# Second buffer for the token rows, GpSimd's scatters and VectorE's post-processing moved, and the last batch's steps at slots 0 to 7

**Profile.** The page is one execution under the profiler, slowest core; times in us unless marked ns, Lnnn a source line. Parts: engine busy times, 40 slices in busy tenths (PEclk is TensorE's granted clock), DMA queues, the critical chain, the costliest instruction groups (busy, mean ns, idle before and its releaser), DMA issues.

```text
span 367.1 us, 6188 instructions
## 1 busy us (share of the span) xinstructions
PE 293.0 (80%) x1803; PEld 172.2 (47%) x1803; DVE 197.8 (54%) x662; ACT 188.6 (51%) x309; POOL 142.5 (39%) x183
## 2 busy tenths in 40 slices
PE   4698699969998999799971996899691599999500
PEld 2453343333533334335421321189580599999500
DVE  7888159964399813296715450157560344545253
ACT  2255479935785564588960685444331235555200
POOL 6206035520335207534275037005456234454533
PEclk9999999956998558899996899699997589999955
DMA  4200720200110101100111001220112233210072
GB/s 102 87 0 2 136 79 0 78 2 0 40 38 1 41 0 44 36 19 2 39 53 46 0 25 39 58 54 18 48 53 73 60 76 81 68 38 38 36 265 78
DMA packets 19927, 17.93 MB, mean 49 GB/s; under 512 B 4232, under 2 KB 16584, under 8 KB 19896
## 3 DMA queue, kind: packets, MB, share of 16 engines
q1 hardware_dynamic: 16232, 12.80, 13.0%
q0 software_dynamic: 2272, 4.72, 3.6%
q10 hardware_dynamic: 1392, 0.02, 0.2%
HBM read 10.75 MB, written 6.78 MB: 48 GB/s over the span
## 4 chain that ended last, share of the span: by engine, by line
PE 57%; DVE 18%; issue 11%; ACT 4%; SPq 3%; DMA 3%; another core or an unknown queue 1%; POOL 1%; DVEq 0%; POOLq 0%; ACTq 0%
PE AV L1365 15%; PE S L1352 7%; PE R L1503 6%; PE R L1300 3%; PE R L1335 3%; PE AV L1490 3%; PE AV L1431 2%; PE R L1314 2%; PE R L1336 2%; ACT tanh L719 2%; PE R L1490 2%; PE S L1471 2%; PE S L1476 1%; PE S L1472 1%; PE S L1474 1%
## 5 line engine op out<-in xcount | busy, mean ns | idle before, releaser
L719 ACT ACTIVATE tanh<-S 128x1024 f32<-128x1024 f32 x128 | 123.5, 1024 | 54.2 <-PE S L1352 46.5
L1365 PE MATMUL AV<-tanh,gvz 128*32 128x512 f32 x512 | 78.2, 687 | 0.0
L1352 PE MATMUL S<-QA,KA 32*128 32x512 f32 x256 | 55.7, 539 | 10.5 <-ACT tanh L719 5.0
L621 POOL DMA_INDIRECT yrows<-proj,qkT x39 | 37.5, 961 | 47.0 <-DVE proj L1259 44.3
L560 POOL DMA_INDIRECT xrows<-h2x,addr x32 | 31.2, 974 | 42.1 <-DVE h2x L1020 32.8
L746 ACT ACTIVATE sg<-S 128x344 f32<-128x344 f32 x39 | 17.9, 458 | 51.6 <-PE S L1476 42.4
L1250 DVE SCALAR_TENSOR_TENSOR hid<-sg,qkT,S 128x344 f32<-128x344 f32 x39 | 22.3, 572 | 35.9 <-ACT sg L746 27.7
L1503 PE MATMUL R<-wd,hidT 128*128 (+1 forms) x234 | 34.5, 286 | 7.4 <-DVE proj L1259 7.3
L1352 PEld LDWEIGHTS S<-QA,KA 32*128 32x128 f32 x256 | 23.1, 200 | 26.1 <-ACT tanh L719 12.0
L1503 PEld LDWEIGHTS R<-wd,hidT 128*128 128x128 f32 (+1 forms) x234 | 30.8, 200 | 8.3 <-issue 8.3
L488 POOL TENSOR_TENSOR rstd<-ve,mhalf 128x4 f32<-128x4 f32 x12 | 12.6, 1052 | 43.6 <-DVE ve L815 43.5
(11 more groups left out here) (198 smaller groups left out, 554.6 us busy)
## 6 DMA issues: line engine op xcount, KB each, us to landing
qkT<-xrows SPq DMA_DIRECT2D x39, 66.0 KB, 1.8
wraw<-in_L_ffn_Wg SPq DMA_DIRECT2D x8, 172.0 KB, 2.4
wraw<-in_L_ffn_Wu SPq DMA_DIRECT2D x8, 172.0 KB, 2.4
xin<-in_L_attn_x SPq DMA_DIRECT2D x4, 256.0 KB, 3.0
wd<-in_L_ffn_Wd SPq DMA_DIRECT2D x8, 128.0 KB
room<-yrows SPq DMA_DIRECT2D x4, 256.0 KB, 3.8
gvz<-yrows SPq DMA_DIRECT2D x4, 256.0 KB, 4.3
out_x<-xin SPq DMA_DIRECT2D x4, 256.0 KB, 2.0
```

What stands on the lines that cost most here:

```text
L621: pool.indirect_dma_start(yrows, bass.IndirectOffsetOnAxis(ap=xg.bitcast(I32)[:, j % XRING, D:D + 1], axis=0), yv[:, j % YRING], None).the ...
L719: a.activation(tanh[:, n % 4], S[:, pr], ACT.Tanh, bias=-THRESHOLD * SHARPNESS, scale=SHARPNESS).then_inc(tanh_ready, 1)
L1352: last = mm(S[:, pr, u], KA[r0:r0 + 32, i, kt * P:(kt + 1) * P], QA[r0:r0 + 32, i, :], start=True, stop=True)
L1365: last = mm(AV[32 * lane:32 * lane + 32, :], gvz[:, kt, i, lane], tanh[:, n % 4, lane % 2], start=s == 0, stop=s == STEPS - 1)
```

**Timings so far.**

| | before |
|---|---|
| time, median of 3 runs | 368.07 us (366.54 to 372.96) |
| the profiled execution: its time, its span | 368.83 us, 367.1 us |
| TensorE busy, matmuls | 293.0 us (80%) |
| VectorE busy | 197.8 us (54%) |
| ScalarE busy | 188.6 us (51%) |
| GpSimd busy | 142.5 us (39%) |
| mean granted TensorE clock | 0.872 |

**Computes.**

```python
mod = (silu(c) @ wmod).reshape(4, 6, 1, 128)
sa, ca, ga, sb, cb, gb = (mod[:, n] for n in range(6))
ga = (2 * (ga >= 0) - 1) * maximum(abs(ga), 0.25)      # gb likewise
h = layernorm(x) * (1 + ca) + sa
# attention: 16 heads of 8, q and k of unit length
resonance = 0.5 + 0.5 * tanh((q @ k.T - 0.27) * 15.0)
fused = (resonance * gate_q[:, None] * gate_k[None, :]) @ v
x = x + ga * (fused @ w_o + b_o)
h = layernorm(x) * (1 + cb) + sb
logits = h @ Ws + bs                                    # 8 experts
topk_w, topk_idx = top_k(logits, 2); topk_w = softmax(topk_w)
y = sum over the two: topk_w * (silu(h @ Wg[e]) * (h @ Wu[e])) @ Wd[e]
x = x + gb * y
```

**Modification.** The row buffer gets a second half, taken in turn by even and odd batches, so that `post_center(b)` waits for the scatters of batch b - 2 instead of b - 1. On GpSimd the scatters of batch 0 are cut in two groups of four, the first behind `residual(1)` and the second ahead of `residual(2)`; those of batch 1 go behind `residual(2)`; `norm2` comes earlier in each batch. On VectorE the post-processing of batch b - 1 goes between the qkv copies of batch b + 1, the gates of the first half and `wog` between the qkv copies of batch 1, the gates of the second half to the end of batch 3. The step tables of TensorE and ScalarE follow. The last batch's projection goes ahead of the expert slots, its other steps to slots 0 to 7 (before: 2 to 10).

```diff
--- before.py
+++ after.py
@@ -59,14 +59,14 @@
     GATE_STEP, TURN_STEP, OPERAND_STEPS, SUMS_STEP = 8, 9, (12, 13, 14, 15), 5
     HEAT_START = (6, 20, 8, 4)
     HEAT_SUMS = 2
-    PROJ_STEPS = (0, 6, 6, 1)
-    H2T_STEPS = (0, 10, 10, 3)
-    LOGIT_STEPS = (0, 11, 11, 5)
-    RANK_STEPS = (0, 13, 13, 7)
-    TURN_W_STEPS = (0, 15, 15, 8)
+    PROJ_STEPS = (0, 2, 2, 1)
+    H2T_STEPS = (0, 6, 6, 3)
+    LOGIT_STEPS = (0, 8, 8, 5)
+    RANK_STEPS = (0, 14, 11, 7)
+    TURN_W_STEPS = (0, 13, 12, 8)
     HEAT_STEPS = (5, 6, 7, 8, 9, 10, 11, 12, 14)
     HEAT_LAST = (1, 2, 3, 4, 5, 6, 7, 8, 9, 10, 11, 12, 13, 14, 15)
-    LAST_X1, LAST_CENTER, LAST_NORM, LAST_TURN, LAST_LOGIT, LAST_RANK = 2, 3, 4, 6, 8, 10
+    LAST_CENTER, LAST_NORM, LAST_TURN, LAST_LOGIT, LAST_RANK = 0, 1, 3, 5, 7
     FIRST_STEPS = (1, 4, 5)
     MODS_FIRST = 4
     NG = 2 * HEADS
@@ -158,8 +158,8 @@
         mv2 = sb("mv2", [P, TT, 2])
         ve2 = sb("ve2", [P, TT])
         rstd2 = sb("rstd2", [P, TT])
-        h2x = sb("h2x", [P, TOP, TT, ROW])
-        h2 = h2x[:, 0, :, 0:D]
+        h2x = sb("h2x", [P, 2, TOP, TT, ROW])
+        h2s = [h2x[:, n, 0, :, 0:D] for n in range(2)]
         pads = sb("pads", [P, E, ROW])
 
         tri = sb("tri", [P, P], BF16)
@@ -548,17 +548,18 @@
 
             def second_rows(b):
                 pool.wait_ge(h2_ready, b + 1)
-                link(g.tensor_copy(h2x[:, 1, :, 0:D], h2))
-                link(g.tensor_copy(h2x[:].bitcast(I32)[:, :, :, D:D + 1], ids[:, :, TT * b:TT * (b + 1)].unsqueeze(3)))
-
-            def store_rows(b):
+                link(g.tensor_copy(h2x[:, b % 2, 1, :, 0:D], h2s[b % 2]))
+                link(g.tensor_copy(h2x[:].bitcast(I32)[:, b % 2, :, :, D:D + 1],
+                                   ids[:, :, TT * b:TT * (b + 1)].unsqueeze(3)))
+
+            def store_rows(b, picks):
                 pool.wait_ge(w_ready, b + 1)
                 pool.wait_ge(addr_ready, b + 1)
-                for k in range(TOP):
+                for k in picks:
                     for tt in range(TT):
                         n = TT * b + tt
                         pool.indirect_dma_start(xrows, bass.IndirectOffsetOnAxis(ap=addr[:, k, n:n + 1], axis=0),
-                                                h2x[:, k, tt], None).then_inc(x_stored[b], 16)
+                                                h2x[:, b % 2, k, tt], None).then_inc(x_stored[b], 16)
 
             def norm2(b):
                 power(rstd2[:], ve2[:], var2_ready, b + 1).then_inc(rstd2_ready, 1)
@@ -571,50 +572,63 @@
             g.memset(hid[:], 0.0)
             g.memset(h2x[:], 0.0)
             pad_ids((NK + E) * P, 1)
-            for i in range(2):
-                weights(i)
-                squares(1, i)
+            squares(1, 0)
+            weights(0)
+            squares(1, 1)
+            weights(1)
             unit_qk(1)
             norm(2, 0)
+            pool.wait_ge(mod_ready, 1)
+            pool.wait_ge(s_bo, 16)
+            g.tensor_tensor(gab[:], mod[:, :, 2], bo[:].unsqueeze(1).to_broadcast([P, B, D]),
+                            ALU.mult).then_inc(gab_ready, 1)
             weights(2)
             gated(1)
             norm(2, 1)
+            pool.wait_ge(gab_ready, 1)
+            residual(0)
             weights(3)
-            pool.wait_ge(mod_ready, 2)
-            pool.wait_ge(s_bo, 16)
-            g.tensor_tensor(gab[:], mod[:, :, 2], bo[:].unsqueeze(1).to_broadcast([P, B, D]),
-                            ALU.mult).then_inc(gab_ready, 1)
-            pool.wait_ge(gab_ready, 1)
-            for b in range(1, B - 1):
-                n = NW // B * b
-                residual(b - 1)
-                weights(n)
-                squares(b + 1, 0)
-                squares(b + 1, 1)
-                weights(n + 1)
-                unit_qk(b + 1)
-                norm2(b - 1)
-                second_rows(b - 1)
-                gated(b + 1)
-                if b + 2 < B:
-                    norm(b + 2, 0)
-                    norm(b + 2, 1)
-                weights(n + 2)
-                weights(n + 3)
-                store_rows(b - 1)
-            n = NW // B * (B - 1)
-            residual(B - 2)
-            weights(n)
-            weights(n + 1)
-            norm2(B - 2)
-            second_rows(B - 2)
-            weights(n + 2)
-            store_rows(B - 2)
-            weights(n + 3)
-            residual(B - 1)
+
+            weights(4)
+            norm2(0)
+            squares(2, 0)
+            squares(2, 1)
+            second_rows(0)
+            weights(5)
+            unit_qk(2)
+            norm(3, 0)
+            weights(6)
+            gated(2)
+            norm(3, 1)
+            weights(7)
+            residual(1)
+
+            store_rows(0, (0,))
+            weights(8)
+            norm2(1)
+            squares(3, 0)
+            squares(3, 1)
+            second_rows(1)
+            weights(9)
+            unit_qk(3)
+            weights(10)
+            gated(3)
+            weights(11)
+            store_rows(0, (1,))
+            residual(2)
+            store_rows(1, range(TOP))
+
+            norm2(2)
+            weights(12)
+            second_rows(2)
+            weights(13)
+            store_rows(2, range(TOP))
+            weights(14)
+            weights(15)
+            residual(3)
             pad_ids(NK * P, 2)
-            norm2(B - 1)
-            second_rows(B - 1)
+            norm2(3)
+            second_rows(3)
 
             def scatter(j):
                 pool.wait_ge(y_ready, j + 1)
@@ -624,7 +638,7 @@
 
             for j in range(SLOTS):
                 if j == LAST_RANK - 1:
-                    store_rows(B - 1)
+                    store_rows(B - 1, range(TOP))
                 scatter(j)
 
 
@@ -794,16 +808,15 @@
                 v.tensor_scalar(mod[:, 0, 1], r[:, D:2 * D], 1.0, None, ALU.add).then_inc(ring_free, 1)
                 dve.wait_ge(ring_free, 1)
 
-            def mod_gates(half):
+            def mod_gates(half, sign, size):
 
                 m = mod[:, :, 3 * half + 2]
                 dve.wait_ge(*freed("mod", B - 1, 1))
-                if half == 1:
-                    dve.wait_ge(mod_ready, 1)
-                v.tensor_scalar(h2[:], m, 0.0, 0.5, ALU.is_ge, ALU.subtract)
-                link(v.scalar_tensor_tensor(h2T[:], m, -1.0, m, ALU.mult, ALU.max))
-                link(v.tensor_scalar(h2T[:], h2T[:], 0.25, 2.0, ALU.max, ALU.mult))
-                v.tensor_tensor(m, h2[:], h2T[:], ALU.mult).then_inc(mod_ready, 1)
+                v.tensor_scalar(sign, m, 0.0, 0.5, ALU.is_ge, ALU.subtract)
+                link(v.scalar_tensor_tensor(size, m, -1.0, m, ALU.mult, ALU.max))
+                link(v.tensor_scalar(size, size, 0.25, 2.0, ALU.max, ALU.mult))
+                v.tensor_tensor(m, sign, size, ALU.mult).then_inc(mod_ready, 1)
+                dve.wait_ge(mod_ready, half + 1)
 
             def stats(src, st, mv, ve, var_sem):
                 for tt in range(TT):
@@ -962,9 +975,11 @@
 
             def post_center(b):
 
+                h2 = h2s[b % 2]
                 if b >= 1:
                     dve.wait_ge(ring_full, USE[("h2T", b - 1)] + 1)
-                    dve.wait_ge(x_stored[b - 1], 16 * TOP * TT)
+                if b >= 2:
+                    dve.wait_ge(x_stored[b - 2], 16 * TOP * TT)
                 for tt in range(TT):
                     last = v.scalar_tensor_tensor(h2[:, tt], x1[:, b, tt], mv2[:, tt, 0:1], mod[:, b, 4],
                                                   ALU.subtract, ALU.mult)
@@ -1016,8 +1032,8 @@
 
                 dve.wait_ge(th_ready, b + 1)
                 t = th[:, TT * b:TT * (b + 1)].unsqueeze(2)
-                v.tensor_scalar(h2x[:, 0, :, D + 1:D + 2], t, 0.5, 0.5, ALU.mult, ALU.add)
-                v.tensor_scalar(h2x[:, 1, :, D + 1:D + 2], t, -0.5, 0.5, ALU.mult, ALU.add).then_inc(w_ready, 1)
+                v.tensor_scalar(h2x[:, b % 2, 0, :, D + 1:D + 2], t, 0.5, 0.5, ALU.mult, ALU.add)
+                v.tensor_scalar(h2x[:, b % 2, 1, :, D + 1:D + 2], t, -0.5, 0.5, ALU.mult, ALU.add).then_inc(w_ready, 1)
 
             def ranks(b):
 
@@ -1119,12 +1135,17 @@
             prep_hT(1)
             prep_xnT(1)
             prep_qkv(1, 0)
+            prep_operands(0, 1)
+            mod_gates(0, fT[:].rearrange("p (b d) -> p b d", d=D), h2T[:])
+            prep_qkv(1, 1)
+            dve.wait_ge(s_wo, 16 * HEADS)
+            v.tensor_tensor(wog[:], wo[:].unsqueeze(1).to_broadcast([P, B, D]), mod[:, :, 2],
+                            ALU.mult).then_inc(wog_ready, 1)
+            prep_qkv(1, 2)
             weights(0)
-            prep_operands(0, 1)
-            for tt in range(1, TT):
-                prep_qkv(1, tt)
+            prep_qkv(1, 3)
+            prep_operands(0, 2)
             weights(1)
-            prep_operands(0, 2)
             prep_gqt(0)
             prep_operands(0, 3)
             prep_rn(1)
@@ -1135,19 +1156,14 @@
             prep_lo(1)
```

(68 more changed lines are left out.)

**Forecast.** TensorE was taken to set the pace, alternating with ScalarE's tanh at about 2.6 us a step, with winnable time in its stalls. Terms 3 + 3.3 + 2 + 4 = 12.3 us off 368.1 gave 356 us, between 348 and 364.

**Effect.** Run time went down by 7.6%.

| | before | after |
|---|---|---|
| time, median | 368.96 us (362.49 to 373.27, 10 runs) | 339.75 us (335.2 to 341.34, 10 runs) |
| ratio, 95% interval | | 0.9238 [0.9171, 0.9305] |
| the profiled execution: its time, its span | 368.83 us, 367.1 us | 333.93 us, 332.2 us |
| TensorE busy, matmuls | 293.0 us | 275.3 us |
| VectorE / ScalarE / GpSimd busy | 197.8 / 188.6 / 142.5 us | 199.4 / 188.1 / 143.0 us |

The kernel became faster by 7.6%; the medians differ by 29 us. The ratio is that of the fast runs alone, so it is not quite that of the medians (0.921). The profiled execution of the changed kernel (333.93 us) is quicker than any run behind its median, so a comparison of the two traces (34.9 us) shows more than the medians do. The work of the other three engines is the same to 2 us; TensorE does the same 1803 matmuls in 17.7 us less busy time.

A forecast was written before the change was run, and what follows sets the result against it.

The forecast's parts named there:

- Start of batch 3: Start of batch 3: residual goes ahead of the scatters, norm2 stands behind them; transposes start near 197.5 instead of 200.4, 3 us won.
- End of batch 0: End of batch 0: gates leave or move ahead, operand copy goes before hn; TensorE's 3.34 us wait goes, 3.3 us won.
- Batch 2's start: Around the start of batch 2: the same regrouping, with four scatters in place of eight, estimated at 2 us won.
- Expert slots: Expert slots: batch 3's ranks come three slots earlier; TensorE's 3.37 us wait and part of the slow clock go, 4 us won.
- The idle time without a fitting releaser: Expert slots: the stretch where ScalarE idles 5.20 us with no releaser shown belongs to the scatters and stays.
- The other side: Twelve scatters push batch 2's norm2 past 200; post-processing between qkv copies holds TensorE about 1.5 us in three batches: 370 us.

**Why the time fell by more than twice what was forecast.**

The main cause: VectorE's queue held TensorE up at the end of batch 0 and in the last steps of batch 1. Waits of 3.34 us and 1.50 us there came with 13.7 and 23.9 us at TensorE's lower clock (1.2 GHz), in which a step took about 4.5 us in place of 2.5. The change takes VectorE's long runs out of the way, these waits go, and batch 1 runs at full clock throughout. With both orders of VectorE put back (and GpSimd's work and the step tables to match) and the rest of the change kept, the kernel took 354.8 us where it takes 339.8, so the orders carry 15 of the 29 us, and batch 1 was again 53 us at a clock of 0.76.

The forecast was 12.3 us won, 356 us in all; the kernel took 339.75. The step that failed is the count of what there was to win. I took it to be TensorE's idle time in a few stalls, and had no term at all for the last steps of batch 1, where the traces show 10.9 us. Point by point:

- Start of batch 3, forecast 3 us: right by the traces. I said that the residual would no longer wait but that norm2 would stand behind eight scatters. So it does: TensorE's wait fell from 9.27 to 7.06 us, and the batch from 57.5 to 54.9 us. The runs do not confirm it by themselves: the kernel before with only the second buffer and the early residuals shows the shorter wait (6.13 us) and takes the same time (366.1 against 367.5 us, ratio 1.0006 [0.9954, 1.0059]).
- End of batch 0, forecast 3.3 us, the idle time read before TensorE's matmul: the place right, the size wrong. By the traces steps 14 and 15 gave 6.1 us and the first step of batch 1 another 2.3. The 3.3 us counted the wait and not the 13.7 us at the lower clock behind it. With the early part of VectorE's queue put back, the 3.29 us wait and the 13.7 us at the lower clock returned, batch 0 took 51.6 us, and the kernel 344.8 us.
- In step 3 of batch 0 there was a stall that the sum did not have (5.4 us, now 2.5): VectorE stood 6.87 us before the first weight cast, whose DMA had not landed, with an operand copy and three qkv copies behind it. It brought little, as the start and the first two steps became slower: step 3 ended only 0.9 us earlier (at 45.3 in place of 46.2).
- Batch 2's start, forecast 2 us as an estimate: too small. By the traces its first five steps took 18.2 us and now take 13.3, so 4.9 us.
- The last steps of batch 1, no term in the sum: this is where it failed. The moved post-processing was counted only at the boundary of a batch. Its old place was behind the dots, ahead of the copies that the operands of the next batch need, and TensorE waited 1.50 us in step 11 for its copy of h2T; with that wait filled, it waited 2.51 us in step 13 for the cast of an operand. Steps 11 to 15 took 23.7 us together, at the lower clock, where they now take 12.8. The page had it: in slices 14 and 15 the clock line read 5 with TensorE at 9 in both, and in the stretch from 120 to 145 us TensorE was busy for 25.0 of 25 us at a clock of 0.60. I read the full busy digits as a stage without slack. With the post-processing of batches 0 and 1 alone put back, batch 1 took 49.1 us in place of 40.6, and the kernel 345.5 us.
- Expert slots, forecast 4 us: the place right. With the last batch's steps back at slots 2 to 10 the kernel took 343.6 us, 3.9 more, which is not clear of the spread of the runs. By the traces the stretch gave 7.7 us: the sum counted the wait of 3.37 us for the gathered rows and little of the clock around it, which was 0.57. The idle time without a fitting releaser stayed, as said.
- The other side, post-processing between the qkv copies holding TensorE 1.5 us in each batch: the trace shows step 2 at 3.4 us against 2.3 to 2.5 for its neighbours, 1 us a batch, against the 10.9 us won in batch 1 alone.

That the clock is a cause of its own, and not only a sign of waits, was shown on the kernel before: with two of its waits filled by matmuls of zeros and VectorE untouched, it took 363.1 us against 368.4 (ratio 0.9821 [0.9714, 0.9927]). How much of the 29 us it makes is an estimate. The changed kernel's own runs spread from 333.9 us at a mean clock of 0.926 to 341.3 us at 0.905; at two levels only, that is 49.4 and 64.9 us at the lower one, so a microsecond there costs about 0.48 us (7.4 / 15.4; a line through all 12 runs gives 0.44). Between the means of the two kernels' runs (mean clock 0.866 and 0.913) the lower level fell from 98 to 59 us, which at 0.44 to 0.48 is 17 to 19 us of the 29. The busy time agrees: of the 34.9 us between the two traces, 17.7 are TensorE's busy time for the same matmuls, the rest is idle time. The Trainium skill ("TensorE: Matmul & The Clock Gate", section "HAM oscillation — how this bites in real kernels") charges such a stretch with its duration times (1 - 1.2/2.4), one half; the 0.44 to 0.48 of these runs agree.

What stays open: with both orders back there were still 13.6 us to the kernel before. By the medians 3.9 of them are the slots. For the rest the traces point at batch 2 (3.7 us) and batch 3 (3.7 us). In batch 2 the gain was there in each kernel that has four scatters in place of eight at its start, and absent with the second buffer and early residuals alone, but the division of the scatters was never run alone. Nor was VectorE's order ever put back without GpSimd's, though the profile names VectorE's copies as what TensorE waited for. Whether the effects of the two orders simply add is open as well: alone they cost 5.0 and 5.7 us, both 15.0, but by the profiled executions 12.0 and 10.2, and both 20.5.

**What to carry to other kernels.**

Read the clock digits of a stage before its busy digits: a stage that was 97% busy at 0.76 had nearly a quarter to give here (53.3 to 40.6 us), and what held it was a short wait ahead of the slow stretch, on another engine's queue. In an in-order queue, put long work with a late deadline (post-processing, gates) ahead of a short copy that TensorE will need only where that copy is not yet due; and put nothing that waits for a DMA ahead of such copies. Moving one instruction ahead of a burst helps only if the next one in the chain does not stand behind the same burst.

**What the runs showed of the hardware that was not expected.**

- The clock fell behind waits as short as 1.50 us (kernel before, step 11 of batch 1) and stayed at the lower level for 23.9 us while TensorE was busy throughout. At that level eight value matmuls took 1.94 us in place of 1.06. The length of a single wait does not settle it: one of 2.86 us in step 3 of batch 0 (3.11 us with the early part of VectorE's queue put back) left the clock at its full level.
- VectorE's four tensor_scalars of hn took 3.14 us while GpSimd ran two long tensor_tensors: the first two took 1.30 and 1.42 us and ended within 0.1 us of GpSimd's two, the last two took 0.33 us each. In the changed kernel the four took 1.50 us with GpSimd idle for most of them, and 1.11 us with the early part of VectorE's queue put back. As TensorE waited 3.29 us there all the same, the slow hn alone is not what makes that wait. The Trainium skill ("SBUF — State Buffer", section "Who interferes with whom") says that the two engines share a pair of ports, that a tensor_scalar whose operands allow it uses both, and that whoever comes second is then blocked for a whole instruction; the ends of these rows agree, and no run here varied this alone.
- In every kernel two slots took about 6.5 and 7.2 us (5.1 and 8.6, or 7.7 and 5.8, in two) where others take 2.1, around the last batch's eight scatters and the eight stores of the pads. In the kernel before and the changed one ScalarE idled 5.38 us there and then 5.20 or 4.51 us, and the profile names nothing that fits as a releaser. They moved with the scatters, from slots 12 and 13 to 9 and 10, and back when the last batch's steps were put back. What holds the engines there wasn't tried.
